# A decoder layer on one core: eight matmuls on zeros in every turn of TensorE's order, and new orders of the steps for all engines

**Profile.** How to read it: one execution, slowest core, us unless ns; L and a number is a source line. 1 busy time by engine, 2 the same in 40 slices (tenths; PEclk the granted TensorE clock), 3 DMA queues, 4 the chain that set the end, 5 groups by cost and what they waited for, 6 DMA issues and landing times.

```text
span 945.8 us, 19149 instructions
## 1 busy us (share of the span) xinstructions
PE 853.9 (90%) x6397; PEld 666.7 (70%) x6400; DVE 580.9 (61%) x1376; ACT 425.6 (45%) x833; POOL 349.9 (37%) x512
## 2 busy tenths in 40 slices
PE   2678999999999999999878889999999999999997
PEld 2565665666656666666544478978989899999996
DVE  5246767788777788777856255446445555454554
ACT  1122556655566555565444434333433334444342
POOL 4011114333553335543333443633734343333441
PEclk8655998989988889888886799999999999999999
DMA  6122220122211222212220033433434454434442
GB/s 205 26 60 74 77 76 27 54 78 77 78 36 51 71 77 78 59 37 61 78 82 3 24 117 127 135 116 129 143 130 147 126 185 140 141 133 133 133 135 97
DMA packets 62225, 88.89 MB, mean 94 GB/s; under 512 B 7296, under 2 KB 42320, under 8 KB 62160
## 3 DMA queue, kind: packets, MB, share of 16 engines
q1 hardware_dynamic: 62128, 88.03, 30.0%
q0 software_dynamic: 32, 0.02, 0.0%
HBM read 59.23 MB, written 2.38 MB: 65 GB/s over the span
## 4 chain that ended last, share of the span: by engine, by line
PE 73%; DVE 10%; issue 6%; ACT 5%; DMA 2%; SPq 2%; POOL 2%; DVEq 0%; ACTq 0%; POOLq 0%
PE bank L1070 21%; PE bank L1058 19%; PE bank L1001 6%; PE bank L916 4%; PE bank L930 4%; DVE xnegmax L732 2%; PE bank L897 2%; PE bank L886 2%; PE bank L971 2%; PE bank L907 2%; PE bank L951 2%; DMA XQK<-xmax_rows 1%; PE bank L937 1%; PE bank L1009 1%; PE bank L977 1%
## 5 line engine op out<-in xcount | busy, mean ns | idle before, releaser
L1070 PE MATMUL bank<-Q,K 128*128 128x256 f32 x1088 | 201.7, 283 | 4.9 <-DVE XQK L830 4.7
L807 DVE SCALAR_TENSOR_TENSOR xprobs<-bank,probs 128x512 f32<-128x512 f32 x136 | 93.9, 690 | 171.9 <-PE bank L1058 160.6
L1070 PEld LDWEIGHTS bank<-Q,K 128*128 128x128 f32 x1088 | 177.6, 191 | 18.6 <-issue 5.3
L536 ACT ACTIVATE xprobs<-bank 128x512 f32<-128x512 f32 x256 | 141.2, 596 | 87.1 <-PE bank L916 85.6
L586 ACT ACTIVATE K<-xprobs 128x512 fp32r<-128x512 f32 x136 | 86.0, 633 | 204.6 <-DVE xprobs L807 204.5
L732 DVE TENSOR_REDUCE xnegmax<-bank 128x2 f32<-128x512 f32 x256 | 165.5, 679 | 20.3 <-PE bank L907 20.3
L1070 PE MATMUL bank<-Q,XQK 128*128 128x256 f32 x544 | 153.9, 283 | 0.0
L1058 PE MATMUL bank<-x_hi,Q 128*128 128x512 f32 x544 | 149.7, 396 | 3.9 <-DVE logits L796 1.1
L464 POOL CAST Q<-w_sb 128x256 fp32r<-128x256 f32 x136 | 54.7, 402 | 211.7 <-PE bank L1070 206.1
L830 DVE TENSOR_TENSOR XQK<-xprobs,K 128x512 fp32r<-128x512 f32 x136 | 109.8, 807 | 10.1 <-ACT xprobs L587 10.1
L916 PE MATMUL bank<-XQK 32*128 32x256 f32 x512 | 103.0, 391 | 9.3 <-DMA XQK<-xmax_rows 5.6
(11 more groups left out here) (127 smaller groups left out, 1100.7 us busy)
## 6 DMA issues: line engine op xcount, KB each, us to landing
probs<-gates_dram SPq DMA_DIRECT2D x68, 512.0 KB, 3.8
w_sb<-experts SPq DMA_DIRECT2D x68, 256.0 KB, 2.7
XQK<-xqk_parts SPq DMA_DIRECT2D x48, 256.0 KB, 2.7
Q<-qk_hi SPq DMA_DIRECT2D x64, 64.0 KB, 2.7
K<-qk_hi SPq DMA_DIRECT2D x32, 128.0 KB, 3.1
ctx<-ctx_in SPq DMA_DIRECT2D x16, 128.0 KB, 2.3
Q<-qk_lo SPq DMA_DIRECT2D x32, 64.0 KB, 2.7
K<-qk_lo SPq DMA_DIRECT2D x16, 128.0 KB, 3.3
```

The lines of the kernel that those rows point to most:

```text
L536: nc.scalar.activation(xprobs[:, :, n, :], exp_ring[slot][:].rearrange("p (k t) -> p k t", k=NX), ACT.Exp, scale=XSCALE).then_inc(x2c_done, 1)
L807: nc.vector.scalar_tensor_tensor(out=act1[u], in0=bank[4 + u][:], scalar=0.0, in1=groot[side][:, blk, :], op0=ALU.max, op1=ALU.mult).then_ ...
L1070: mm = pe.matmul(bank[tile // 2][:, (tile % 2) * D:(tile % 2 + 1) * D], r(a[u][:, t * P:(t + 1) * P]), r(w[side][:, 2:4, :]), start=False, ...
```

**Old kernel.**

| what | value |
|---|---|
| time, median of 3 runs | 943.82 us (943.32 to 952.73) |
| the profiled execution | 948.08 us, its span 945.8 us |
| TensorE matmul busy | 853.9 us (90%) |
| VectorE busy | 580.9 us (61%) |
| ScalarE busy | 425.6 us (45%) |
| GpSimd busy | 349.9 us (37%) |
| mean granted TensorE clock | 0.901 of full speed |
| chain that ended last | TensorE 73%, VectorE 10%, issue 6%, ScalarE 5% |

**Reference program.**

```python
x = x + attn(layernorm(x), wq, bq, wk, bk, wv, bv, wo, bo)                 # 16 heads, 128 x 128 scores
x = x + xattn(layernorm(x), ctx, ctx, Wq, bq, Wk, bk, Wv, bv, Wo, bo)      # 16 heads, 256 x 256 scores
x = x + ffn(layernorm(x), Wr, br, W1, W2, Ws1, Ws2)

def ffn(h):                       # gate is zero outside the chosen experts
    idx, w = route(h, Wr, br)     # top 2 of each group, top 4 groups, top 6 experts
    for w1, w2, g in zip(W1, W2, gate.T):
        acc = acc + g[:, None] * (square(relu(xf @ w1.T)) @ w2.T)
    return acc + square(relu(h @ Ws1.T)) @ Ws2.T
```

**Change tried.** TensorE's list gets eight steps named `warm` in each turn. Each is one matmul of 128 columns of weights, all zero, on 512 columns of zeros (BF16), into `pv_bank`. It waits until the last content of that bank has been copied out, and nothing reads what it writes. The lists of all five engines are laid out anew around these steps: the steps are the same, but their order and their lags differ, and the turn begins at another point of the cycle. The lists of VectorE, ScalarE, GpSimd and SyncE are left out here.

```diff
--- before.py
+++ after.py
@@ -20,31 +20,32 @@
 
 ORDER = {
     "PE": """
-    x2c 4 @4, x1c 3 @3, x2c 5 @4, qk 0 @1, x2c 6 @4, x1c 4 @3, x1c 5 @3, x2c 7 @4, xpv 0 @4, x1c 6 @3, x2c 8 @4,
-    x1c 7 @3, x2c 9 @4, xpv 1 @4, p2 0 @2, v @1, p2 1 @2, qk 1 @1, p2 2 @2, qk 2 @1, qk 3 @1, p2 3 @2, pv 0 @2,
-    pv 1 @2, pv 2 @2, pv 3 @2, x2c 10 @4, x1c 8 @3, x2c 11 @4, norm @2, x1c 9 @3, x1c 10 @3, x2c 12 @4, x1c 11 @3,
-    attnT @2, x2c 13 @4, wo @2, x1c 12 @3, x2c 14 @4, x2c 15 @4, x1c 13 @3, xpv 2 @4, x1c 14 @3, x1c 15 @3, gT @6,
-    xqk @2, xv @3, xpv 3 @4, xmT @3, xnorm 0 @4, p1 0 @1, p1 1 @1, xnorm 1 @4, x3T @5, p1 2 @1, logits @5, xattnT @4,
-    p1 3 @1, xT @0, x2c 0 @3, x2c 1 @3, y @4, x2c 2 @3, x1c 0 @2, x1c 1 @2, x1c 2 @2, x2c 3 @3, mT @1
+    warm 3 @5, y @6, warm 4 @5, x2c 2 @5, x1c 0 @4, x1c 1 @4, x2c 3 @5, warm 5 @5, warm 6 @5, xT @2, mT @3, x2c 4 @5,
+    x1c 2 @4, x1c 3 @4, x2c 5 @5, xpv 0 @5, x2c 6 @5, x1c 4 @4, x1c 5 @4, x2c 7 @5, qk 0 @2, qk 1 @2, p2 0 @3,
+    p2 1 @3, qk 2 @2, qk 3 @2, p2 2 @3, p2 3 @3, xpv 1 @5, x1c 6 @4, x1c 7 @4, x2c 8 @5, x2c 9 @5, pv 0 @3, pv 1 @3,
+    pv 2 @3, pv 3 @3, x2c 10 @5, x1c 8 @4, x1c 9 @4, norm @3, x2c 11 @5, x1c 10 @4, warm 7 @5, attnT @3, x2c 12 @5,
+    x1c 11 @4, x2c 13 @5, wo @3, warm 0 @4, x1c 12 @4, x1c 13 @4, x2c 14 @5, x2c 15 @5, v @2, x1c 14 @4, x1c 15 @4,
+    xqk @3, xpv 2 @5, xpv 3 @5, gT @7, xmT @4, p1 0 @2, xnorm 0 @5, p1 1 @2, xnorm 1 @5, xv @4, p1 2 @2, warm 1 @4,
+    x3T @6, p1 3 @2, warm 2 @4, xattnT @5, logits @6, x2c 0 @4, x2c 1 @4
     """,
...
@@ -94,7 +95,7 @@
     RING = {"score": 3, "exp": 2, "A": 1, "B": 1, "pv": 1}
 
     def fill_of(name, n):
-        if name in ("p1", "x1c", "p2", "x2c"):
+        if name in ("p1", "x1c", "p2", "x2c", "warm"):
             return name, n
         if name == "xnorm":
             return f"xnorm{n}", 0
@@ -107,7 +108,9 @@
     for _, steps in turns("PE"):
         for name, n, b in steps:
             fill = fill_of(name, n) + (b,)
-            if fill not in bank_of:
+            if name == "warm":
+                filled_before[fill] = fills["pv"][-1] if fills["pv"] else None
+            elif fill not in bank_of:
                 kind = KINDS[fill[0]]
                 k = len(fills[kind])
                 bank_of[fill] = k % RING[kind]
@@ -958,6 +961,12 @@
                     for g in range(4):
                         mm = pe.transpose(A[:, g * P:(g + 1) * P], pv_sb[:, g, :], eye_m)
                     mm.then_inc(norm_in, 1)
+                elif name == "warm":
+
+                    if b == 0:
+                        pe.wait_ge(consts_set, 2)
+                    bank_free(pe, b, name, n)
+                    pe.matmul(pv_bank[:], zeros[:, 0:P], zeros[:], start=True, stop=True)
                 elif name == "attnT":
                     after(pe, attn_done, b)
                     bank_free(pe, b, "attnT")
```

More of the change, by code:

```diff
@@ L29 @@
+    x1c 11 @4, x2c 13 @5, wo @3, warm 0 @4, x1c 12 @4, x1c 13 @4, x2c 14 @5, x2c 15 @5, v @2, x1c 14 @4, x1c 15 @4,
+    xqk @3, xpv 2 @5, xpv 3 @5, gT @7, xmT @4, p1 0 @2, xnorm 0 @5, p1 1 @2, xnorm 1 @5, xv @4, p1 2 @2, warm 1 @4,
+    x3T @6, p1 3 @2, warm 2 @4, xattnT @5, logits @6, x2c 0 @4, x2c 1 @4
     """,
     "DVE": """
-    gates 7 @6, ln1s @0, gates 8 @6, ln3a @5, gates 9 @6, gates 10 @6, gates 11 @6, gates 12 @6, gates 13 @6,
-    gates 14 @6, gates 15 @6, qk @1, ln1a @0, x1c 6 @3, x1c 7 @3, x1c 8 @3, rsum @2, norm @2, x1c 9 @3, attnT @2,
@@ L33 @@
[L33 to L36, removed]
+    x1c 1 @3, mT @2, gates 2 @6, x1c 2 @3, gates 3 @6, gates 4 @6, gates 5 @6, ln1s @0, x1c 3 @3, gates 6 @6,
@@ new lines @@
+    gates 7 @6, gates 8 @6, gates 9 @6, gates 10 @6, gates 11 @6, ln3s @5, gates 12 @6, gates 13 @6, x1c 4 @3,
+    x1c 5 @3, ln3a @5, qk @1, ln1a @0, gates 14 @6, x1c 6 @3, gates 15 @6, x1c 7 @3, x1c 8 @3, rsum @2, norm @2,
+    x1c 9 @3, attnT @2, x1c 10 @3, x1c 11 @3, wo @2, ln2s @2, ln2a @2, x1c 12 @3, ln2b @2, x1c 13 @3, x1c 14 @3,
+    x1c 15 @3, xqk @2, ln3b @5, xmT @3, xrsum 0 @4, xnorm 0 @4, p1 0 @1, xrsum 1 @4, p1 1 @1, ln1b @0, xnorm 1 @4,
+    logits @5, p1 2 @1, gates 0 @5, p1 3 @1, gates 1 @5, y @4, x1c 0 @2
@@ L37 @@
     """,
     "ACT": """
-    x3T @5, xattnT @4, xT @0, logits @5, x2c 0 @3, x2c 1 @3, x2c 2 @3, x2c 3 @3, mT @1, x2c 4 @3, x2c 5 @3, x2c 6 @3,
-    x2c 7 @3, x2c 8 @3, x2c 9 @3, xpv 1 @3, p2 0 @1, p2 1 @1, p2 2 @1, v @0, p2 3 @1, qk @0, pv @1, x2c 10 @3,
-    x2c 11 @3, x2c 12 @3, x2c 13 @3, x2c 14 @3, x2c 15 @3, gT @5, xqk @1, xv @2, xpv 3 @3, xmT @2
+    x2c 13 @4, x2c 14 @4, x2c 15 @4, xqk @2, v @1, xpv 3 @4, gT @6, xmT @3, xv @3, x3T @5, xattnT @4, logits @5,
+    x2c 0 @3, x2c 1 @3, x2c 2 @3, x2c 3 @3, mT @1, x2c 4 @3, x2c 5 @3, xT @0, x2c 6 @3, x2c 7 @3, p2 0 @1, p2 1 @1,
@@ L42 @@
+    p2 2 @1, p2 3 @1, xpv 1 @3, qk @0, x2c 8 @3, pv @1, x2c 9 @3, x2c 10 @3, x2c 11 @3, x2c 12 @3
     """,
     "Pool": """
-    root 3 @6, ln2a @2, x3T @6, ln1a @0, ln3a @4, x_bo @1, root 0 @5, root 1 @5, qk @0, root 2 @5
+    ln2a @3, root 2 @7, root 3 @7, ln3a @6, x3T @7, ln1a @0, x_bo @2, qk @1, root 0 @6, root 1 @6
     """,
     "SP": """
-    max @1, q_rows @0, k_rows @0, x_reset @1, xv @2, x_rows @1, xmax @2, gT @5
+    x_reset @3, gT @7, max @2, q_rows @1, k_rows @1, x_rows @2, xmax @3, xv @3
```

**Predicted.** TensorE was taken as nearest its limit in the attention stage (busy 46.53 of 50 us, clock 0.86). A turn gains 3.4 - 1.1 = 2.3 us, about 32 us over 14 turns; two thirds, 22 us, gives 922 us, range 897 to 952.

**Outcome.** Change in run time: -2.7%.

The changed kernel takes 921.94 us (median of 4 runs, 919.84 to 923.70) against 946.38 us before (4 runs, 943.32 to 952.73): ratio 0.973, 95% interval 0.967 to 0.979. Its profiled execution took 921.88 us, with a span of 919.4 us (945.8 before).

A forecast was written before the change was run, and what follows sets the result against it.

The forecast's parts named there:

- The expert stage: Expert stage, after the attention stage: holds clock 1.00 already and should keep its length.
- the whole gain to the zeros: Attention stage: the prediction's gain was dips ending, 2.3 us a turn after 1.1 us for the eight matmuls on zeros.
- All dips gone gains 2.3 us a turn: Attention stage: with the dip wholly gone a turn gains 3.4 - 1.1 = 2.3 us, about 32 us over some 14 turns.
- the reserve on it: Attention stage: some dips stay or only shorten and VectorE gives new waits, so about two thirds of the gain, 22 us.
- A dip of 6.8 us costs 3.4 us: TensorE, attention stage: wholly busy in the 6.8 us dip, it does 3.4 us of full-speed work, losing 3.4 us a turn.
- The zeros extend a turn by 1.1 us: TensorE, attention stage: eight matmuls at 0.275 us add at most 2.2 us; about half falls into idle time, 1.1 us extends the turn.
- The way to a slower end: Attention stage: dips stay or TensorE waits longer for VectorE; zeros cost about 16 us, time 960 us; slower by over 1%: 0.17.

**Why the prediction was right in its time, and wrong in what does it.**

The forecast was 922 us by way of the clock: the eight matmuls on zeros in each turn would end most of the falls to half speed in the attention stage, each worth 3.4 us, and pay about 1.1 us a turn for it. The kernel took 921.94 us. That the time was hit so closely is luck: two terms of the sum were too high and nearly cancel, and a third was too low.

**The main cause: the dips of the clock went away.** Before, TensorE ran at clock 0.89 over eleven steady turns of 29.10 us; after, at 1.00 over turns of 26.88 us. The 15 turns from the first to the last self-attention value product gave 31.5 us of the span; a 2.2 us later start of them and 2.3 us more behind them took some back. The expert stage kept its 407 us, as forecast. That the clock does it, and not shorter waits, is shown by a run with the old orders: with the zeros put into them TensorE stood idle 2.19 us a turn, nearly the 2.27 us of before, yet the clock was 1.00, a turn took 27.37 us, and the kernel took 0.979 of its time (928.76 us). So the clock gives 1.7 of the 2.2 us a turn; the other 0.5 us go with the shorter waits of the new orders (1.67 us idle).

**The zeros are not what the change needs: this step failed.** The prediction gave the whole gain to the zeros and looked on the new orders only as a risk of longer waits. With the zeros taken out and the new orders kept, the kernel took 923.02 us, 0.976 of the time before, within the interval of the full change (0.973, 0.967 to 0.979). The orders do it mainly by way of the clock too. Without zeros, a turn of the new orders at clock 0.88 took 29.03 us and a turn of the old ones at 0.88 took 29.00 us; at 1.00 the new ones took 26.5 us. They made falls of the clock rare (27 us at half speed between 110 and 450 us, against 79 us), which by the price of a dip measured below is some 21 of the 24.1 us that eleven turns gained (an estimate). Beside that they shorten waits a little. So the two halves of the change remove mostly the same loss: 0.979 by the zeros alone, 0.976 by the orders alone, 0.973 by both. Adding their gains would have given 0.955.

**"All dips gone gains 2.3 us a turn": nearly right; the reserve on it was wrong.** The forecast counted on two thirds of that gain, for dips that stay and for new waits. The dips went wholly in the steady turns, and the gain was 2.22 us a turn. The 922 us came out because the sum took two thirds of 2.3 us over 14 turns, 22 us, where the runs have 2.1 us over 15 turns less 5 us at the ends.

**"A dip of 6.8 us costs 3.4 us": too high.** The forecast took TensorE, recorded as wholly busy in the dip, for doing half of what it does at full clock. In the new orders without zeros, a turn with one dip of 6.8 us took 29.03 us, turns with one of 3.4 us 27.22 us, and turns with none 26.5 us. So the dips cost 2.5 us and 0.7 us, where half their length would be 3.4 and 1.7 us. TensorE's recorded busy time itself rose by less than half the dip, 2.3 us in the turn with the long dip and 1.2 us in those with the short one, and in the short ones idle time fell besides, from 2.0 to 1.5 us. The record of the steps shows where the rest went. The same steps, 45 matmuls, took 6.56 us almost wholly within that dip (168.18 to 174.74 us) and 4.52 us at full clock in another turn (302.99 to 307.51 us). The rows give start and duration in us; each group shows the first of these steps, sixteen value products of cross-attention in their midst, and the step right behind the last:

```profile
168.18 0.72 PE L919 MATMUL bank<-XQK 32*128 32x256 f32 x2
...
170.41 1.93 PE L1010 MATMUL bank<-xprobs,XV 128*32 128x256 f32 x16
...
174.74 0.89 PE L900 MATMUL bank<-Q,K 128*128 128x256 f32 x4
```

```profile
302.99 0.50 PE L919 MATMUL bank<-XQK 32*128 32x256 f32 x2
...
304.76 1.07 PE L1010 MATMUL bank<-xprobs,XV 128*32 128x256 f32 x16
...
307.51 0.73 PE L900 MATMUL bank<-Q,K 128*128 128x256 f32 x4
```

Sixteen matmuls in a row nearly doubled, from 1.07 to 1.93 us; the mixed steps ahead of them grew only from 1.77 to 2.23 us. So a stretch recorded as wholly busy at full clock does not all double at half clock. The Trainium skill, page "TensorE: Matmul & The Clock Gate", section "Terms", puts the penalty at the time below full clock times what is missing of it, which is half here. These runs measured less: 2.5 us, where an estimate by the page is 3.4 us.

**"The zeros extend a turn by 1.1 us": too high as well.** The forecast took 0.275 us for each of the eight and let half fall into idle time. With the new orders at clock 1.00, a turn took 26.88 us in mean with the zeros and 26.5 us without, so they cost about 0.4 us; TensorE's busy time rose by 0.7 us, or 0.09 us for each. Doubling them at an unchanged clock of 1.00 added 0.71 us a turn, again 0.09 us each. The two terms that were too high nearly cancel: 3.4 - 1.1 was the 2.3 us of the forecast.

**The way to a slower end did not open.** The forecast's slow case was that the dips stay, or that TensorE waits longer for VectorE. The clock did not fall in the steady turns, and TensorE's idle time went down, from 2.27 to 1.67 us a turn.

What stays open is which move in the new orders keeps the clock up. Moving one step (the value projection of cross-attention) back or forth made new waits instead: 950.28 us when put back in the new orders without zeros, where that step then waited 1.3 us a turn for its PSUM bank, and 998.57 us when moved alone in the old ones, where a transfer queue stood still behind it for 38.0 us in 250 us (4.1 us before).

**What to carry to other kernels.**

Where the granted clock falls once in each turn of a pipeline, first price a dip by comparing turns with and without one in the same kernel rather than by half its length, and do not add up remedies that remove the same dip: here cheap matmuls on zeros and a better order of real work each brought nearly all of the gain. Matmuls on zeros are the smaller edit to try first; a price test (the zeros doubled) shows what they cost once the clock is up. In a pipeline of fixed lists for each engine, one step is not moved alone: look at which bank it shares and which queue waits for it.

**What the runs showed of the hardware.**

The clock fell although TensorE had no long pause. The windows view of the kernel before shows 7 us ahead of a dip and 7 us from its start; TensorE was busy 5.65 of the first 7 us, and the longest single waits listed on the timeline of that stretch were 0.49 and 0.45 us:

```profile
283.00:290.00 7.00, 5.65 (x57) 4.43 (x45) 5.65 (x17) 2.66 (x8) 0.00 (x0) 1.00 0.46 144
290.00:297.00 7.00, 7.00 (x47) 4.29 (x47) 5.61 (x18) 4.47 (x9) 0.00 (x0) 0.51 0.01 4
```

In the new orders without zeros, the like stretches, one that ends in a dip and one that does not:

```profile
161.00:168.00 7.00, 6.25 (x50) 5.02 (x49) 4.97 (x15) 3.32 (x9) 1.43 (x3) 1.00 0.45 148
168.00:175.00 7.00, 7.00 (x52) 4.56 (x49) 6.36 (x27) 4.01 (x9) 0.00 (x0) 0.52 0.01 2
296.00:303.00 7.00, 6.54 (x55) 5.27 (x52) 4.79 (x14) 3.51 (x9) 1.60 (x3) 1.00 0.44 145
303.00:310.00 7.00, 7.00 (x72) 5.28 (x73) 6.73 (x29) 5.45 (x12) 0.00 (x0) 1.00 0.02 5
```

One turn after another of the same program may fall or not, on small differences. Recorded busy time alone does not tell which: in the like stretches of two kernels with eight matmuls on zeros a turn the clock stayed at 1.00, with hardly more busy time in the old orders (5.78 us) and with less in the new ones (6.12 us). First the old orders with the zeros, then the changed kernel:

```profile
272.00:279.00 7.00, 5.78 (x53) 4.48 (x46) 5.33 (x14) 2.29 (x7) 0.00 (x0) 1.00 0.61 160
279.00:286.00 7.00, 6.73 (x79) 4.07 (x75) 6.65 (x26) 5.53 (x13) 0.00 (x0) 1.00 0.02 6
```

```profile
244.00:251.00 7.00, 6.12 (x51) 5.11 (x48) 3.96 (x12) 2.67 (x8) 1.66 (x3) 1.00 0.43 144
251.00:258.00 7.00, 7.00 (x71) 5.02 (x69) 6.73 (x29) 5.69 (x12) 0.00 (x0) 1.00 0.02 5
```

The Trainium skill, page "TensorE: Matmul & The Clock Gate", section "A second HAM failure mode: psum-queue depth-cycling", tells of a kernel in which frequent very short idle times between groups of matmuls make the clock go up and down; this trace agrees, with waits of at most 0.49 us ahead of a dip of 6.8 us. And matmuls whose operands are all zero hold the clock up: it stayed at 1.00 in all eleven steady turns of each of the three kernels with eight or sixteen such matmuls a turn, in the new orders and in the old, where it was 0.89 without them. That it is their work, and not the way they shift the steps around them, was not tested apart.
